# Down projections of the last two images moved into and behind the last image's attention, with the additions shared by three engines

**Profiler page.** How to read it: one execution, slowest core, us unless ns; L and a number is a source line. 1 busy time by engine, 2 the same in 40 slices (tenths; PEclk the granted TensorE clock), 3 DMA queues, 4 the chain that set the end, 5 groups by cost and what they waited for, 6 DMA issues and landing times.

```text
span 1479.1 us, 34197 instructions
## 1 busy us (share of the span) xinstructions
PE 1403.7 (95%) x11780; PEld 1302.3 (88%) x11780; DVE 1146.2 (77%) x2700; ACT 461.3 (31%) x1554; POOL 398.1 (27%) x372
## 2 busy tenths in 40 slices
PE   2799999999999999978999999999999999999996
PEld 1688889888888889978999999999999999999994
DVE  3777787777777777778888878887888788877875
ACT  2256655556555566573200110001100110011000
POOL 1555555555555555542000000000000000000001
PEclk9899999999999999997999999999999999999998
DMA  7644544455555554343100000000000000000000
GB/s 221 153 99 107 122 114 114 115 123 116 123 123 119 119 118 100 75 136 109 37 8 1 7 7 7 0 7 7 7 0 7 7 7 0 7 7 7 7 1 14
DMA packets 88715, 90.99 MB, mean 62 GB/s; under 512 B 13164, under 2 KB 83375, under 8 KB 88671
## 3 DMA queue, kind: packets, MB, share of 16 engines
q1 hardware_dynamic: 72779, 70.17, 19.5%
q10 hardware_dynamic: 13716, 13.73, 3.8%
q0 software_dynamic: 2176, 6.50, 1.5%
HBM read 39.99 MB, written 8.43 MB: 33 GB/s over the span
## 4 chain that ended last, share of the span: by engine, by line
PE 81%; DVE 6%; issue 4%; ACT 4%; DMA 2%; POOL 2%; SPq 1%; ACTq 0%; DVEq 0%; POOLq 0%
PE bank L1551 36%; PE bank L1160 13%; PE bank L1596 12%; PE bank L1236 4%; PE bank L1252 3%; PE bank L1211 3%; ACT prob L800 3%; PE bank L1220 2%; PE bank L1142 2%; DVE masked L967 1%; DVE xn L943 1%; PE bank L1584 1%; PE bank L1569 1%; PE bank L467 1%; DVE x_lo L950 1%
## 5 line engine op out<-in xcount | busy, mean ns | idle before, releaser
L1551 PE MATMUL bank<-me,mx_hi 128*128 128x384 f32 x2048 | 533.3, 342 | 0.0
L1551 PEld LDWEIGHTS bank<-me,mx_hi 128*128 128x128 f32 x2048 | 371.1, 189 | 20.4 <-DVE mx_lo L448 0.3
L1434 DVE SCALAR_TENSOR_TENSOR part<-bank,share,part 128x384 f32<-128x384 f32 x448 | 275.9, 617 | 111.5 <-PE bank L1551 98.0
L1551 PE MATMUL bank<-me,mx_lo 128*128 128x384 f32 x1024 | 345.4, 337 | 0.0
L707 POOL TENSOR_TENSOR rotated<-own_part,other_part 128x512 f32<-128x512 f32 x128 | 162.6, 1293 | 252.9 <-DVE other_part L960 163.2
L1477 DVE SCALAR_TENSOR_TENSOR out_part<-bank,share_n,out_part 128x256 f32<-128x256 f32 x448 | 193.9, 478 | 15.8 <-PE bank L1596 11.3
L800 ACT ACTIVATE prob<-masked,neg_max 128x128 f32<-128x128 f32 x512 | 197.9, 391 | 2.1 <-DVE neg_max L974 2.1
L1551 PEld LDWEIGHTS bank<-me,mx_lo 128*128 128x128 f32 x1024 | 192.8, 188 | 0.0
L1354 POOL TENSOR_TENSOR work<-out_part 128x512 f32<-128x512 f32 x16 | 20.5, 1284 | 592.4 <-DVE out_part L1477 592.4
L1160 PE MATMUL bank<-x_hi,w_hi 128*128 128x256 f32 x512 | 151.8, 297 | 3.2 <-DVE other_part L960 1.7
L712 POOL TENSOR_TENSOR prob<-prob,inv_total 128x512 f32<-128x512 f32 x128 | 139.3, 1099 | 44.4 <-DVE inv_total L980 44.3
(11 more groups left out here) (158 smaller groups left out, 2613.9 us busy)
## 6 DMA issues: line engine op xcount, KB each, us to landing
qk<-rotated SPq DMA_DIRECT2D x512, 64.0 KB, 2.2
x_in<-in_x ACTq DMA_DIRECT2D x16, 768.0 KB, 9.6
stack<-padded SPq DMA_DIRECT2D x39, 288.0 KB
v_cross<-v SPq DMA_DIRECT2D x128, 64.0 KB, 2.0
out<-work POOLq DMA_DIRECT2D x16, 256.0 KB, 2.6
work<-in_w_moe SPq DMA_DIRECT2D x9, 384.0 KB, 4.0
padded<-gray SPq DMA_DIRECT2D x13, 258.0 KB, 2.7
raw<-in_w_moe SPq DMA_DIRECT2D x7, 384.0 KB, 3.4
```

Of the source, the lines that this page charges most:

```text
L1434: nc.vector.scalar_tensor_tensor(out=(qkv if e == EXPERTS - 1 else part)[:, t, :], in0=src, scalar=by, in1=part[:, t, :], op0=ALU.mult, op ...
L1551: last = nc.tensor.matmul(dst, s[:, ct, t * P:(t + 1) * P], w[:, e, ct, :], start=(n == 0), stop=(n == 3 * CT - 1))
```

**Starting point.**

| what | value |
|---|---|
| median of the runs | 1480.23 us |
| the profiled execution's own time | 1480.99 us |
| its span | 1479.1 us |
| TensorE busy (PE) | 1403.7 us, 95% |
| VectorE busy (DVE) | 1146.2 us, 77% |
| ScalarE busy (ACT) | 461.3 us, 31% |
| GpSimd busy (POOL) | 398.1 us, 27% |
| body 14 on TensorE, first expert product to last pair | 1399.06 to 1446.16 us |
| last image's attention, first transposition to first down product | 1446.16 to 1454.68 us |
| the last image's 16 pairs, first product to last addition | 1454.68 to 1472.30 us |
| ScalarE copy of 128x256 out of a bank (`mo_t_hi`, mean of 16) | 385 ns |
| granted TensorE clock, 1450 to 1460 us | 0.66 |

**Computes.**

```python
w = softmax over the experts that the router keeps            # n x e
q = einsum('ne,neh->nh', w, einsum('nc,ech->neh', x, q_proj)) # k and v likewise
scores = einsum('bth,bsh->bts', q, k) / sqrt(128)
o = einsum('bts,bsh->bth', softmax(scores), v).reshape(n, h)
z = einsum('ne,nh->enh', w, o)
out = einsum('enh,ehc->nc', z, o_proj)                         # the down projection
return h + out
```

**Change tried.** The diff leaves bodies 0 to 13 as they are. Body 14 no longer holds down pairs. In body 15 TensorE puts the pairs of image 14 between the steps of the attention of image 15, and the pairs of image 15 follow. Both images use four banks instead of two. Pairs run over the experts first (eight for tile 0, then eight for tile 1). VectorE adds only the even expert of each pair; ScalarE scales the odd expert into one of four slots in SBUF, and GpSimd adds (for the first, copies) it to a second partial sum. GpSimd joins the two partial sums and stores each tile by itself.

```diff
+        late_bank = (bank[5], bank[7], bank[0], bank[1])
+        late_part = (out_part, raw[:, 0, :].rearrange("p (i t c) -> p i t c", i=2, t=TT))
+        late_term = raw[:, 1, :].rearrange("p (s c) -> p s c", s=4)
+        LATE = IMAGES - 2
+        def late_pair(j):
+            return 2 * (j % (EXPERTS // 2)), j // (EXPERTS // 2)
...
+            def late_sums(b):                                  # GpSimd
+                at = b - LATE
+                parts = late_part[at]
+                for j in range(DOWNS):
+                    e, t = late_pair(j)
+                    if e:
+                        pool.wait_ge(late_scaled, DOWNS * at + j + 1)
+                        pool.wait_ge(late_added, DOWNS * at + j)
+                        nc.gpsimd.tensor_tensor(parts[:, 1, t, :], parts[:, 1, t, :], late_term[:, j % 4, :],
+                                                ALU.add).then_inc(late_added, 1)
+                    else:
+                        pool.wait_ge(late_scaled, DOWNS * at + j + 1)
+                        nc.gpsimd.tensor_copy(parts[:, 1, t, :], late_term[:, j % 4, :]).then_inc(late_added, 1)
+                    if e == EXPERTS - 2:
+                        pool.wait_ge(late_step, DOWNS * at + j + 1)
+                        pool.wait_ge(late_added, DOWNS * at + j + 1)
+                        pool.wait_ge(stored, 16 * (LATE + TT * at))
+                        nc.gpsimd.tensor_tensor(result[:, t, :], parts[:, 0, t, :], parts[:, 1, t, :],
+                                                ALU.add).then_inc(late_summed, 1)
+                        pool.wait_ge(late_summed, TT * at + t + 1)
+                        pool.dma_start(out[b, t * P:(t + 1) * P, :], result[:, t, :]).then_inc(stored, 16)
...
+            def late_scale(b, first, last):                    # ScalarE
+                at = b - LATE
+                for j in range(first, last):
+                    e, t = late_pair(j)
+                    act.wait_ge(late_step, DOWNS * at + j + 1)
+                    positive(act, late_added, DOWNS * at + j - 3)
+                    nc.scalar.activation(late_term[:, j % 4, :], late_bank[j % 4][:, COLS:2 * COLS], ACT.Copy,
+                                         scale=share_n[:, t, e + 1:e + 2]).then_inc(late_scaled, 1)
+            def last_body(b):
...                                                             # qkt
+                late_scale(LATE, 0, 3)
...                                                             # exp
+                late_scale(LATE, 3, 9)
...                                                             # prob_t
+                late_scale(LATE, 9, 12)
+                late_scale(LATE, 12, DOWNS)
+                act.wait_ge(mixed, b + 1)
+                act.wait_ge(down_done, DOWNS * b)
+                nc.scalar.activation(mo_t_hi[:, :], attn_bank[:, 0:ROWS], ACT.Copy).then_inc(mo_hi_done, 1)
+                late_scale(b, 0, DOWNS)
...
+            def late_add(b, first, last):                      # VectorE
...
+                    dve.wait_ge(down_done, DOWNS * b + j + 1)
...
+                    if e:
+                        dve.wait_ge(late_step, DOWNS * at + j)
+                    before = parts[:, 0, t, :] if e else h_all[:, b * TT + t, :]
+                    nc.vector.scalar_tensor_tensor(out=parts[:, 0, t, :], in0=late_bank[j % 4][:, 0:COLS],
+                                                   scalar=share_n[:, t, e:e + 1], in1=before,
+                                                   op0=ALU.mult, op1=ALU.add).then_inc(late_step, 1)
+            def last_body(b):
+                late_add(LATE, 0, 3)
+                attention_max(b)
+                late_add(LATE, 3, DOWNS)
+                split_mixed(b)
+                dve.wait_ge(late_scaled, DOWNS)
+                normalise_shares(b)
+                late_add(b, 0, DOWNS)
...
+            def late_down(b, first, last):                     # TensorE
...
+                    positive(pe, late_scaled, DOWNS * at + j - 3)
+                    for i, (s, w) in enumerate(((mo_t_hi, mo_hi), (mo_t_hi, mo_lo), (mo_t_lo, mo_hi))):
+                        last_pass = nc.tensor.matmul(late_bank[j % 4][:, :], s[:, t * P:(t + 1) * P], w[:, e:e + 2, :],
+                                                     start=(i == 0), stop=(i == 2))
+                    last_pass.then_inc(down_done, 1)
+            def last_body(b):
+                transpose_qk(b)
+                late_down(LATE, 0, 3)
+                token_scores(b)
+                late_down(LATE, 3, 9)
+                transpose_prob(b)
+                late_down(LATE, 9, 12)
+                mix_values(b)
+                late_down(LATE, 12, DOWNS)
+                late_down(b, 0, DOWNS)
```

More of the change, by code:

```diff
@@ L288, in build, with last_images @@
         turn_bank, attn_bank = bank[4], bank[6]
+        late_bank = (bank[5], bank[7], bank[0], bank[1])
[4 more added lines that the diff above has]
+            return 2 * (j % (EXPERTS // 2)), j // (EXPERTS // 2)
+        def last_images(b):
+            return isinstance(b, int) and b >= LATE
         logit_ps = turn_bank[:, 0:TT * EXPERTS].rearrange("p (t e) -> p t e", t=TT)
@@ L341, in build @@
         down_step = sem("down_step")
+        late_step = sem("late_step")
+        late_scaled = sem("late_scaled")
+        late_added = sem("late_added")
+        late_summed = sem("late_summed")
         summed = sem("summed")
@@ L1351, in body @@
                     m_norm_root(pool, b + 2)
+                if last_images(b):
+                    if b == IMAGES - 1:
+                        late_sums(LATE)
+                        late_sums(IMAGES - 1)
+                    return
                 positive(pool, stored, 16 * b)
@@ L1358, in _ @@
             bodies(pool, body)
-            pool.wait_ge(stored, 16 * IMAGES)
+            pool.wait_ge(stored, 16 * (LATE + 2 * TT))
         @block.scalar
@@ L1377, in _ @@
             act.wait_ge(m_lo_ready, EXPERTS)
+            def late_scale(b, first, last):
[7 more added lines that the diff above has]
+            def last_body(b):
+                act.wait_ge(qk_turned, b + 1)
+                act.wait_ge(m_scores, b)
+                nc.scalar.activation(qkt[:, :, :], turn_bank[:, :].rearrange("p (a c) -> p a c", a=2),
+                                     ACT.Copy).then_inc(qkt_done, 1)
+                late_scale(LATE, 0, 3)
+                act.wait_ge(m_bias_done, b + 1)
+                act.wait_ge(m_turned, b)
+                for t in range(TT):
+                    last = nc.scalar.activation(m_prob[:, t, :], attn_bank[:, t * ROWS:(t + 1) * ROWS], ACT.Exp,
+                                                bias=m_bias[:, 1, t:t + 1], scale=SCORE_SCALE,
+                                                accum_out=m_total[:, t:t + 1])
+                last.then_inc(m_exp, 1)
+                late_scale(LATE, 3, 9)
+                act.wait_ge(m_turned, b + 1)
+                nc.scalar.activation(m_prob_t[:, :, :], attn_bank[:, :].rearrange("p (a c) -> p a c", a=TT),
+                                     ACT.Copy).then_inc(m_prob_t_done, 1)
+                late_scale(LATE, 9, 12)
[4 more added lines that the diff above has]
+                late_scale(b, 0, DOWNS)
             def body(b, project, front):
+                if isinstance(b, int) and b == IMAGES - 1:
+                    last_body(b)
+                    return
                 act.wait_ge(qk_turned, b + 1)
@@ L1480, in add_down @@
                     ins.then_inc(down_step, 1)
+            def late_add(b, first, last):
+                at = b - LATE
+                parts = late_part[at]
+                for j in range(first, last):
+                    e, t = late_pair(j)
+                    dve.wait_ge(down_done, DOWNS * b + j + 1)
+                    if j == 0:
+                        dve.wait_ge(share_n_done, b + 1)
+                        if at == 0:
+                            dve.wait_ge(summed, LATE)
+                    if e:
[12 more added lines that the diff above has]
+                late_add(b, 0, DOWNS)
             for piece in range(6, ROUTER_PIECES):
@@ L1506, in body @@
                         m_split_x_low(dve, b + 2, 0)
-                    if 13 <= k < 27:
+                    if 13 <= k < 27 and not last_images(b):
                         add_down(b, k - 13)
@@ L1533, in body @@
                     dve.wait_ge(shifted, 2 * (b + 2))
-                for j in range(DOWNS - 2, DOWNS):
-                    add_down(b, j)
+                if not last_images(b):
+                    for j in range(DOWNS - 2, DOWNS):
+                        add_down(b, j)
             bodies(dve, body)
@@ L1598, in down_step_pair @@
                 last.then_inc(down_done, 1)
+            def late_down(b, first, last):
+                at = b - LATE
+                for j in range(first, last):
+                    e, t = late_pair(j)
+                    if j == 0:
```

(10 more changed lines are left out.)

**Forecast.** GpSimd was taken to bind: 1438.3 + 32 x 0.82 + 3 x 1.7 + 1.0 - 0.8 put the last issue at 1469.8 against 1474.00 us. Saving about 4.5 us, forecast 1475.6 us, range 1471.5 to 1479.5.

**Effect.** New time over old: 0.9985, so close to no change.

| | before | after |
|---|---|---|
| median of 20 runs each | 1481.45 us | 1479.28 us |
| ratio, 95% interval | | 0.9985, 0.9978 to 0.9991 |
| profiled execution, span | 1480.99, 1479.1 us | 1479.25, 1477.5 us |
| first expert product of body 14 to last expert addition of image 15 (starts) | 1399.06 to 1444.97: 45.91 us | 1399.73 to 1435.84: 36.11 us |
| from there to the issue of the last store ("the tail" below) | to 1474.00: 29.03 us | to 1472.78: 36.94 us |

The kernel is 2.2 us faster, 0.15%. The traces give nearly the same sum: 9.80 us less ahead of the tail, 7.91 us more in it, 0.4 us less behind it, together 2.3 us. (The two spans differ by 1.6 us only, as the profiled execution after came to body 14 0.67 us later; the code up to there is the same.)

A forecast was written before the change was run, and what follows sets the result against it.

The forecast's parts named there:

- the likeliest outcome named: Whole kernel: faster by over 0.2%, chance 0.73; within 0.2% had 0.20, slower by over 0.2% had 0.07.
- Body 14 gets shorter by its down pairs: Body 14: 16 pairs, 11.2 us of TensorE, leave it; last expert product ends near 1435.0 us instead of 1444.8.
- GpSimd binds, not TensorE or the hand-over: Last two images' pairs: GpSimd's 0.82 us a pair exceeds TensorE's 0.70; TensorE-bound with a 2.2 us hand-over would save 7 us.
- When GpSimd starts: Image 14's first pair: GpSimd starts at about 1438.3 us, once that pair has passed VectorE and ScalarE.
- That it then runs without a break: GpSimd from 1438.3 us on: all 32 pairs counted at its own 0.82 us each.
- The pace of one addition: GpSimd's 128x256 addition: estimated 0.67 us plus some 0.15 us waiting on its own previous one, 0.82 us a pair.
- A join and a store cost GpSimd 1.7 us a tile: End of each tile: 0.67, 0.30 and 0.72 us on GpSimd, counted three times ahead of the last tile's.
- the old 5.1 us: From the last store's issue to the span's end: 5.1 us stay, slightly less for half the bytes.
- VectorE binds in the last image's pairs, 0.97 us a pair: Kernel before, last image: two pairs per 1.94 us, for four VectorE additions of 1.71 us and a wait.
- The strongest way to the other side: GpSimd's dependent addition takes 1.0 us with its wait: 32 take 5.8 us more, gain gone, time 1481.5 us.

**Why the prediction named the right engine and forecast twice the gain.**

**The outcome and its main cause.** The forecast was 1475.6 us, 4.6 us faster than the 1480.23 us known then, in a range of 1471.5 to 1479.5; measured were 1479.28 against 1481.45 us, 2.2 us faster (ratio 0.9985, 0.9978 to 0.9991). The time is in the range, by 0.2 us, but the gain is under half of the forecast, and the likeliest outcome named, faster by over 0.2%, did not come: the ratio lies within 0.2%, though its interval reaches a little beyond. Of the 3.7 us by which the time missed, 2.5 are gain that did not come; the other 1.2 are the kernel before, whose median over 20 runs is 1481.45 us and not 1480.23. The main cause of so small a gain is GpSimd. The move brings image 15's last expert addition 9.80 us closer to the start of body 14, and the stretch from there to the last store's issue grows by 7.91 us, because GpSimd's chain of copies, additions, joins and store issues fills it; with VectorE adding both experts the same stretch grows by only 1.8 us, from 29.03 to 30.82. With half of the columns left out of GpSimd's additions the kernel took 1473.21 us, and with VectorE adding both experts and GpSimd only joining and storing 1472.34 us, against 1481.66 us for the kernel before. The move is what gains: with VectorE adding alone over the two old banks the kernel took 1478.67 us, as fast as the whole change. Four banks then shorten the stretch by 5.4 us, and the sharing lengthens it again by 6.1.

**Body 14 gets shorter by its down pairs: right.** Forecast were 9.8 us (1444.8 to 1435.0); the traces show 45.91 against 36.11 us, 9.80. TensorE set the pace there, and the expert steps kept their 1.04 us.

**GpSimd binds, not TensorE or the hand-over: right.** Were TensorE the limit, the forecast had the last store issued near 1467 us; with half of GpSimd's columns left out it was at 1467.04, in an execution that came to body 14 0.76 us later than the one before. The pause of TensorE between the images was forecast at 2.2 us and is 2.59 us, and it costs nothing. With buffers of its own for image 15's attention output the gap went away, TensorE then waited 0.55 and 1.40 us for banks, and the stretch behind the last expert addition stayed at 36.97 against 36.94 us.

**When GpSimd starts: right. That it then runs without a break: wrong.** Forecast was a start at 1438.3 us; with the 0.67 us by which this execution ran later, 1439.02 is 1438.35. But the sum had every pair at GpSimd's own pace from there. The first tile took 9.57 us where the sum had 8.06. GpSimd stood idle for 0.60 and 0.90 us in it, each time for a term from ScalarE:

```profile
1438.93 1.07 DVE L1574 SCALAR_TENSOR_TENSOR out_part<-bank,share_n,out_part 128x256 f32<-128x256 f32 x2 [0.50 <-PE bank L1717]
1439.45 1.06 ACT L1428 ACTIVATE raw<-bank,share_n 128x256 f32<-128x256 f32 x2 [0.51 <-DVE out_part L1574]
...
1441.08 0.48 ACT L1440 ACTIVATE work<-bank,m_bias 128x256 f32<-128x256 f32 x1 [0.56 <-DVE m_bias L1521]
...
1441.99 1.22 ACT L1428 ACTIVATE raw<-bank,share_n 128x256 f32<-128x256 f32 x3
```

The second term came late because VectorE's second addition did, 0.98 us after its first, released by TensorE. The fourth term, at 1441.99, came behind the two exponentials of the attention, which had waited for VectorE's maxima. Up to its join the first tile took 7.93 us, the later ones 6.6 to 6.7: the idle times are worth 1.3 us of the 2.3 us by which the last issue came later than forecast (1472.78 - 0.67 = 1472.11 against 1469.8).

**The pace of one addition: mis-sized.** The sum had 0.82 us, 0.67 for the addition and 0.15 for its wait; they came every 0.87 to 0.88 us, the addition itself taking 0.73. Halving the 1.25 us of a 128x512 sum had left too little of a fixed part: with the widths 128, 256 and 512 at 0.46 us (half of each addition), 0.73 us (the changed kernel) and 1.28 us (the mean of the joins of before), 128 columns cost about 0.27 us, 2.1 ns a column, and some 0.18 us is fixed, an estimate from these three. The copy and the seven additions of a tile took 6.6 to 6.7 us up to the join, against 6.36 in the sum, which is 1.2 us over the four tiles; the joins with their stores took 1.60 to 1.64 instead of 1.7 us and give 0.3 back. With the 1.3 us of idle time that makes up the 2.3 us to within 0.1.

**A join and a store cost GpSimd 1.7 us a tile: right to 0.1 us, and they lay on the chain.** With the first three stores issued by SyncE the kernel took 1475.30 us and the stretch behind the last expert addition was 2.8 us shorter. Behind the last issue the forecast kept the old 5.1 us or slightly less; it was 4.7.

**"VectorE binds in the last image's pairs, 0.97 us a pair": the number is right, the reason was not.** This is the step that hid the larger gain. In the kernel before TensorE waited too: of every two pairs, the first weight load of one waited 0.57 us and that of the other 0.30 us for VectorE to leave the bank.

```profile
1469.58 0.19 PEld L1596 LDWEIGHTS bank<-mo_hi,mo_t_hi 128*128 128x128 f32 x1 [0.57 <-DVE out_part L1477]
...
1470.41 0.19 PEld L1596 LDWEIGHTS bank<-mo_hi,mo_t_hi 128*128 128x128 f32 x1 [0.30 <-DVE out_part L1477]
```

VectorE starts an addition every 0.39 us, 0.78 a pair, once four banks keep it supplied; with the move, VectorE alone and only two banks the pair took 0.97 us again and the kernel 1478.67 us. The 0.97 us were an exchange: TensorE could not refill a bank before VectorE had left it, and VectorE then waited 0.22 us in every two pairs for the product. Four banks cure that: 1472.34 us. Sharing cures nothing: it puts 0.87 us a pair on GpSimd in place of 0.78 us on VectorE, plus the joins and stores. Sharing over four banks but without the move gave 1481.73 us against 1482.01 before, ratio 0.9997 (0.9988 to 1.0006). Additions of 128x256 start every 0.87 us on GpSimd in the changed kernel and, weighted, every 0.39 us on VectorE when it adds both experts, 2.2 times as often.

**The strongest way to the other side: did not come.** It was a GpSimd addition of 1.0 us with its wait, which would have made the time 1481.5 us; at 0.87 us the gain shrank but stayed.

**What to carry to other kernels.**

When work is shared out to an idle engine, add up that engine's whole program in the stretch, its waits on itself and its store issues included, and set it against what the first engine would need once it is well supplied; here 0.87 us a pair and 1.7 us a tile replaced 0.78 us. Before calling an engine slow because of its time per item, look whether it waits for a bank: two pairs per 1.94 us with an idle 0.22 us was an exchange over two banks, and four banks with the same engine gave 1.57 us. A gap on an engine that is ahead is no target, as the 2.59 us here that could be removed without effect.

**What the runs showed of the hardware.**

- In the changed kernel a GpSimd addition or join that waits for its own previous addition or copy comes 0.13 to 0.15 us after that one's end. With VectorE adding both experts over four banks its additions of 128x256 last 0.47 to 0.49 us each in the trace and start every 0.39 us, though each also waits for the one before the last; when a row counts several, the last duration has to be taken off before dividing.
- In the changed kernel issuing a store of 128 KB held GpSimd for 0.56 to 0.60 us, after 0.30 us of waiting for the join. Taking such a store off its program brought the next copy 0.91 us closer.
- In the changed kernel a single-input copy of 128x256 took GpSimd 0.39 to 0.41 us, an addition of the same size 0.73 us.
- Before, the TensorE product of 128x512 at 1444.77 us lasts 0.40 us in the trace, and the next two start at 1445.01 and 1445.24 us, 0.24 and 0.23 us apart; so the 0.70 us of a pair of three products are taken from start to start, not from durations.
- Before, with the attention alone on TensorE, the granted clock (1.00 is full speed in the profile) was 1.00 up to 1452 us and 0.50 in 1453 to 1459 us, behind idle times of 0.69, 2.04 and 0.69 us; a pair cost 1.28 us there instead of 0.70. After, with the other image's pairs between the steps, it was 1.00 from 1436.5 to 1466 us, and the single gap of 2.59 us did not lower it. With the sharing tried without the move the clock was 0.50 again at the start of the pairs (1455.0 to 1460.5 us), and TensorE's 1.28 us a pair are what GpSimd waited for there: its first additions started 1.28 us apart. The views by windows (columns as above), two of before and two of after:

```profile
1450.00:1460.00 10.00, 7.63 (x21) 4.80 (x21) 3.54 (x10) 1.55 (x6) 0.00 (x0) 0.66 0.07 26
1454.70:1458.70 4.00, 4.00 (x9) 2.76 (x10) 1.75 (x4) 0.00 (x0) 0.00 (x0) 0.50 0.00 0
```

```profile
1450.40:1453.00 2.60, 0.03 (x1) 0.03 (x1) 0.98 (x3) 1.27 (x4) 2.17 (x4) 1.00 0.00 0
1453.00:1461.00 8.00, 8.00 (x35) 6.50 (x36) 5.44 (x12) 3.92 (x9) 6.56 (x11) 1.00 0.05 17
```
